# Scores with keys on partitions in a graph attention kernel: no probability transposes, two maximum groups, row sums on GpSimd

**Profiler page.** The page is one execution under the profiler, slowest core; times in us unless marked ns, Lnnn a source line. Parts: engine busy times, 40 slices in busy tenths (PEclk is TensorE's granted clock), DMA queues, the critical chain, the costliest instruction groups (busy, mean ns, idle before and its releaser), DMA issues.

```text
span 255.4 us, 3002 instructions; the slowest of 8 cores (252.6 to 255.4 us)
## 1 busy us (share of the span) xinstructions
PE 246.3 (96%) x1132; PEld 201.2 (79%) x1132; DVE 158.3 (62%) x277; ACT 112.6 (44%) x185; POOL 0.8 (0%) x7
## 2 busy tenths in 40 slices
PE   7399999999999999999999999999999999999994
PEld 7258888788888888888878888888888888888883
DVE  2857795598998979888798565524253725223304
ACT  2048463424255153351339879464646464213100
POOL 1000000000000000000000000000000000000000
PEclk9869999999999999999999999999999999999999
DMA  6999964006164553823490045814040000000004
GB/s 160 258 331 314 294 250 164 3 0 251 77 263 148 250 200 128 326 98 155 121 353 18 3 164 177 272 47 164 3 164 0 0 3 0 0 0 3 0 0 164
DMA packets 6877, 34.01 MB, mean 133 GB/s; under 512 B 848, under 2 KB 848, under 8 KB 3664
## 3 DMA queue, kind: packets, MB, share of 16 engines
q1 hardware_dynamic: 6864, 33.83, 37.9%
HBM read 32.77 MB, written 1.05 MB: 132 GB/s over the span
## 4 chain that ended last, share of the span: by engine, by line
PE 93%; DMA 3%; SPq 1%; DVE 1%; DVEq 0%; issue 0%
PE acc L249 42%; PE work L249 42%; PE work L359 5%; DMA scores<-items 3%; PE acc L282 3%; DVE rows L685 1%; PE work L300 1%; SPq L216 1%; PE work L352 0%; PE acc L335 0%; DVEq L191 0%; SPq L197 0%; DVEq L684 0%
## 5 line engine op out<-in xcount | busy, mean ns | idle before, releaser
L249 PE MATMUL acc<-turned,parts 128*128 128x512 f32 x384 | 95.5, 399 | 0.0
L249 PE MATMUL work<-parts,hq 128*128 128x512 f32 x384 | 87.6, 390 | 0.0
L249 PEld LDWEIGHTS work<-parts,hq 128*128 128x128 f32 x384 | 72.1, 188 | 15.4 <-issue 0.5
L249 PEld LDWEIGHTS acc<-turned,parts 128*128 128x128 f32 x384 | 70.0, 188 | 13.9
L519 DVE TENSOR_TENSOR parts<-raw,parts 128x2048 fp32r<-128x2048 f32 (+2 forms) x24 | 40.9, 1711 | 12.6 <-ACT parts L422 12.6
L519 DVE TENSOR_TENSOR turned<-work,turned 128x512 fp32r<-128x512 f32 x32 | 21.9, 688 | 38.5 <-ACT turned L453 38.5
L485 ACT ACTIVATE penalty<-scores 128x512 f32<-128x512 f32 x32 | 20.3, 634 | 55.0 <-DVE scores L619 54.8
L453 ACT ACTIVATE turned<-work 128x512 fp32r<-128x512 f32 x32 | 18.9, 597 | 39.5 <-PE work L359 39.0
L422 ACT ACTIVATE parts<-raw 128x2048 fp32r<-128x2048 f32 (+2 forms) x24 | 34.4, 1441 | 0.3 <-DMA raw<-items 0.3
L619 DVE SCALAR_TENSOR_TENSOR scores<-work,c_col,rows 128x512 f32<-128x512 f32 x32 | 23.9, 748 | 11.6 <-PE work L249 11.6
L444 ACT ACTIVATE scores<-scores,neg_max 128x512 f32<-128x512 f32 x32 | 22.9, 716 | 0.2 <-DVE neg_max L637 0.2
(11 more groups left out here) (57 smaller groups left out, 109.1 us busy)
## 6 DMA issues: line engine op xcount, KB each, us to landing
raw<-items SPq DMA_DIRECT2D x17, 1024.0 KB, 7.7
rows<-adj_chunks SPq DMA_DIRECT2D x8, 1024.0 KB, 6.1
scores<-items SPq DMA_DIRECT2D x6, 512.0 KB, 10.4
rows<-x SPq DMA_DIRECT2D x4, 256.0 KB, 3.9
rows<-x SPq DMA_DIRECT2D x1, 1024.0 KB, 6.6
out<-rows SPq DMA_DIRECT2D x4, 256.0 KB, 2.2
scores<-items SPq DMA_DIRECT2D x2, 256.0 KB, 9.0
raw<-items SPq DMA_DIRECT2D x1, 512.0 KB, 6.7
```

The lines of the kernel that those rows point to most:

```text
L249: last = nc.tensor.matmul(bank, w(a), m(b), start=start and n == 0, stop=stop and n == len(PARTS) - 1)
```

**Starting point.**

| | before |
|---|---|
| median of 3 runs, us | 257.17 (257.13 to 257.42) |
| span of the profiled execution, slowest core, us | 255.4 |
| TensorE busy, share of the span | 246.3 us, 96% |
| VectorE busy | 158.3 us, 62% |
| ScalarE busy | 112.6 us, 44% |
| GpSimd busy | 0.8 us, 0% |
| chain that ended last: TensorE / DMA | 93% / 3% |

**Reference program.**

```
h = maximum(layernorm(x), 0)                    # x: 4096 x 512
q = h @ Wq.T + bq
k = key @ Wk.T + bk
v = value @ Wv.T + bv                           # key, value: 4096 x 512
scores = (q @ k.T) / sqrt(4096)                 # 4096 x 4096
adj_scores = scores * adj                       # adj is 0 or 1
adj_scores = where(abs(adj_scores) < 1e-05, -1e9, adj_scores)
prob = softmax(adj_scores, axis=-1)
out = x + (prob @ v) @ Wm.T + bm
```

**Patch.** The scores are computed with keys on partitions: the key part is the stationary operand, and the 512 rows of the core stream. The unit is now a *pair* of 128-key blocks in a two-bank PSUM tile (128 x 1024), 16 pairs in all. The row constant, which now lies along the free axis, is written into the PSUM tile ahead (`seed`), and the products add to it. The mask is made by two ScalarE operations (`steepen`: magnitude, then a steep Relu) and one VectorE operation, and scores are kept negated. The row maximum becomes a running elementwise minimum over pairs (`lower`), joined and spread over partitions by small transposes; it is taken for the first 11 pairs and used for them (the first group), then for all 16 and used for the last 5. Before pair 11 is added, the accumulated output and sums of the first group are scaled by the exponent of the difference of the two (the fade). VectorE subtracts the minimum from a pair (`shift`), ScalarE takes the exponent of the pair, and its parts go to TensorE without a transpose. GpSimd adds the exponents up. All of the product of Wv and Wm is made in the head, three quarters of it unsplit, and the second loads of these weights are gone. Keys and values are split in halves of 128 x 1024.

```
+PAIRS = N // P // 2
+FIRST = 11
...
-                def turn(j):
-                    bank = work_free(USE_TURN + j)
-                    pe.wait_ge(exped, T * (j // SUBS + 1))
-                    for t in range(T):
-                        last = nc.tensor.transpose(bank[:, t * P:(t + 1) * P], scores[:, t, j * P:(j + 1) * P], ident[:, :])
...
-                    nc.scalar.activation(turned[:, j % SUBS, 0, :], work[(USE_TURN + j) % 4][:, :], ACT.Copy).then_inc(p_hi, 1)
...
-                    less_hi(turned[:, j % SUBS, 1, :], p_lo, work[(USE_TURN + j) % 4][:, :], turned[:, j % SUBS, 0, :])
...
+        def steep_of(g):
+            if g < PAIRS - 3:
...
+                def m_product(k):
+                    for d in range(KC):
+                        cut = slice(k * D + d * P, k * D + (d + 1) * P)
                         if k < UNSPLIT:
+                            nc.tensor.matmul(bank(4 + d), raw_item(WV)[:, cut], raw_item(WM)[:, k * D:(k + 1) * D],
+                                             start=k == 0, stop=False)
...
+                def score_pair(g):
+                    c = g // 2
+                    item_ready(pe, KEY0 + c, 1)
+                    pe.wait_ge(seeded, g + 1)
+                    for half in range(2):
+                        s = (2 * g + half) % SUBS
                         for k in range(KC):
+                            if g == 0 and half == 0:
                                 pe.wait_ge(qk_hi, k + 1)
                                 pe.wait_ge(qk_lo, k + 1)
+                            last = three(duo[g % 2][:, half, :], lambda a: item_part(KEY0 + c, a, k)[:, s * P:(s + 1) * P],
+                                         lambda b: hq[:, k, b, :], False, k == KC - 1, seeds=True)
+                    last.then_inc(pair_ready, 1)
...
+                for g in range(PAIRS):
+                    score_pair(g)
+                    if g == 5:
+                        pe.wait_ge(bias_parts, 1)
+                        nc.tensor.matmul(bank(5), ones[:, :], sums[:, 1, :], start=True, stop=True).then_inc(bias_ready, 1)
+                    if g == FIRST + 1:
+                        turn_low(1, 6, scores[:, 2 * PAIRS - 2, :])
+                    if g == FIRST + 2:
+                        spread_low(1, 4, scores[:, 2 * PAIRS - 1, :])
...
+                pe.wait_ge(scored, PAIRS - 1)
+                pe.wait_ge(bias_added, 1)
+                for g in range(PAIRS):
+                    pair_here(g)
...
+                        last = block_times_values(2 * g + b, a, g == 0 and b == 0, whole and b == 1, g >= FIRST)
...
+                    if g == 6:
+                        pe.wait_ge(scored, PAIRS)
+                        turn_low(2, 2, scores[:, 0, :])
+                    if g == 7:
+                        spread_low(2, 1, scores[:, 1, :])
+                    if g == PAIRS - 2:
+                        pe.wait_ge(sum_joined, 1)
+                        for t in range(T):
+                            last = nc.tensor.matmul(bank(3)[:, t:t + 1], scores[:, 2, t * P:(t + 1) * P], ones[:, 0:1], start=True, stop=True)
+                        last.then_inc(sum_turned, 1)
...
+                def seed(g):
+                    if g >= 2:
+                        act.wait_ge(scored, g - 1)
+                    nc.scalar.activation(duo[g % 2][:, :, :], both(row_bc[:, :]), ACT.Copy).then_inc(seeded, 1)
+                def steepen(g):
+                    act.wait_ge(scored, g + 1)
+                    if g >= 2:
+                        act.wait_ge(masked, g - 1)
+                    nc.scalar.activation(steep_of(g), pair_of(g), ACT.Abs).then_inc(abs_done, 1)
+                    act.wait_ge(abs_done, g + 1)
+                    nc.scalar.activation(steep_of(g), steep_of(g), ACT.Relu, bias=steep_bias[:, :], scale=-STEEP).then_inc(steep, 1)
+                def exp_pair(g):
+                    act.wait_ge(shifted, g + 1)
+                    nc.scalar.activation(pair_of(g), pair_of(g), ACT.Exp, scale=-1.0 / SCORE_DIV).then_inc(exped, 1)
+                def prob_hi(g):
+                    act.wait_ge(exped, g + 1)
...
+                    nc.scalar.activation(slot_of(g, 0), pair_of(g), ACT.Copy).then_inc(p_hi, 1)
...
+                for g in range(PAIRS - 1):
+                    if g + 2 < PAIRS:
+                        seed(g + 2)
+                    steepen(g)
+                    if g == FIRST + 2:
+                        exp_pair(0)
+                        prob_hi(0)
+                    if g == FIRST + 3:
+                        exp_pair(1)
+                    split_hi(KEY0 + 2 + g // 2, g % 2)
+                for g in range(PAIRS):
+                    if g + 1 < PAIRS:
+                        prob_hi(g + 1)
+                    if g + 2 < PAIRS:
+                        exp_pair(g + 2)
+                    if g == 0:
+                        split_hi(KEY0 + 2 + (PAIRS - 1) // 2, 1)
+                    if g == 2:
+                        steepen(PAIRS - 1)
+                    if g + 4 < PAIRS:
+                        split_hi(VAL0 + 2 + g // 2, g % 2)
...
+                    nc.vector.tensor_tensor(pair_of(g), duo[g % 2][:, :, :], rows[:, c % 2, 2 * (g % 2):2 * (g % 2) + 2, :],
+                                            ALU.mult).then_inc(scored, 1)
...
+                    dve.wait_ge(steep, g + 1)
+                    nc.vector.scalar_tensor_tensor(out=pair_of(g), in0=steep_of(g), scalar=PENALTY, in1=pair_of(g),
+                                                   op0=ALU.min, op1=ALU.subtract).then_inc(masked, 1)
...
+                    nc.vector.tensor_tensor(lowest[:, :, :], lowest[:, :, :], pair_of(g), ALU.min).then_inc(low_done, 1)
...
+                    nc.vector.tensor_tensor(pair_of(g), pair_of(g), both(bank(4 if first else 1)), ALU.subtract).then_inc(shifted, 1)
...
+                for g in range(PAIRS):
+                    with_adj(g)
+                    if g == FIRST + 1:
+                        low_of_rows(1, 6, scores[:, 2 * PAIRS - 1, :])
+                    if g == FIRST + 2:
+                        shift(0)
+                    if g == FIRST + 3:
+                        shift(1)
+                        prob_lo(0)
+                    if g == FIRST + 4:
+                        shift(2)
+                        prob_lo(1)
+                    if 1 <= g <= FIRST + 2:
+                        mask(g - 1)
+                        if g <= FIRST + 1:
+                            lower(g - 1)
+                    if g == FIRST:
+                        join_low(FIRST - 1, scores[:, 2 * PAIRS - 2, :])
+                    if g < KC:
+                        bias_from_wm(g)
...
+                    split_lo(KEY0 + 2 + g // 2, g % 2)
+                for g in range(1, PAIRS):
+                    if g + 2 < PAIRS:
+                        shift(g + 2)
+                    if g + 1 < PAIRS:
+                        prob_lo(g + 1)
+                    if g - 1 + 4 < PAIRS:
+                        split_lo(VAL0 + 2 + (g - 1) // 2, (g - 1) % 2)
+                    if g <= 4:
+                        lower(FIRST + g)
+                        if g <= 3:
+                            mask(FIRST + 1 + g)
+                    if g == 4:
+                        dve.wait_ge(summed, 1)
+                        join_low(PAIRS - 1, scores[:, 0, :])
...
+                    if g == FIRST - 1:
+                        dve.wait_ge(fade_ready, 1)
+                        for d in range(KC):
+                            dve.wait_ge(first_done, d + 1)
+                            nc.vector.tensor_tensor(bank(ATT[d]), bank(ATT[d]), row_bc[:, :], ALU.mult).then_inc(faded, 1)
+                    if g == PAIRS - 2:
+                        dve.wait_ge(summed, PAIRS)
+                        nc.vector.tensor_tensor(scores[:, 2, :], sums[:, 0, :], sums[:, 1, :], ALU.add).then_inc(sum_joined, 1)
...
+                        nc.gpsimd.tensor_copy(sums[:, :, :], pair_of(0)).then_inc(summed, 1)
...
+                    pool.wait_ge(summed, g)
+                    nc.gpsimd.tensor_tensor(sums[:, :, :], sums[:, :, :], pair_of(g), ALU.add).then_inc(summed, 1)
...
-        chunks = adj[mine].reshape(T, P, C, CHUNK).transpose(2, 1, 0, 3).reshape(C * P, T * CHUNK)
+        chunks = adj[mine].reshape(ROWS, C, SUBS, P).transpose(1, 3, 2, 0).reshape(C * P, SUBS * ROWS)
```

More of the change, by code:

```diff
@@ L37 @@
 C = N // CHUNK
-UNITS = C * T
 SUBS = CHUNK // P
-J = C * SUBS
+PAIRS = N // P // 2
+FIRST = 11
 ITEM = KC * CHUNK
-WM, WV = (0, 12), (1, 13)
-WQ, WK, KEY0 = 2, 3, 4
-VAL0 = KEY0 + C + 2
+HALF = ITEM // 2
+WM, WV, WQ, WK, KEY0 = 0, 1, 2, 3, 4
+VAL0 = KEY0 + C
 ITEMS = VAL0 + C
[L46 to L55, removed]
+UNSPLIT = 3
 RAW = 2
@@ L60 @@
 PARTS = ((0, 0), (0, 1), (1, 0))
[L61 to L74, removed]
+SPLITS = [(i, k) for k in range(UNSPLIT, KC) for i in (WM, WV)]
+SPLITS += [(i, k) for i in (WQ, WK) for k in range(KC)]
+SPLITS += [(i, half) for i in range(KEY0, ITEMS) for half in range(2)]
```

(159 more changed lines are left out.)

433 lines of the change are left out of this document (169 added, 264 removed).

**After the run.** The kernel now needs 11.3% more time.

The changed kernel takes 286.25 us (285.57 to 286.52) against 257.15 us: 1.1129 times the time before, 95% interval 1.1104 to 1.1153. The predicted range ended at 267.

The account below looks back on a forecast made before the run. TensorE was taken to bound the kernel where the change acts: 257.2 - 19.5 + 1.5 + 15 + 4 + 1.5 = 259.7 us, called 259 for slight ScalarE overlap, 8 in 10 between 250 and 267.

Parts of the forecast that it names:

- Removed from TensorE's path, 19.5 us of transposes and half a weights' product: TensorE's path: 32 probability transposes, 14 us, and 24 products of the weights' second half, 5.5 us, go; together 19.5 us.
- A serial round in the score stage of two VectorE and four ScalarE operations, 6.6 us, 15 us in all: Score stage: adjacency product, seed, steepening, copy and split wait in turn, 6.6 us against TensorE's 5.44; some 13 rounds, 15 us.
- GpSimd's sums have a whole pair's time each and should not show: GpSimd's row sums: each has a whole pair's time, so no time was added for them.
- Five VectorE operations a pair at the start of the value stage, 6.1 us, and late first probabilities: 4 us: Start of the value stage: five VectorE operations a pair take 6.1 us and first probabilities come late; 4 us added.
- The second group's transposes and the fade on the accumulators: 1.5 us: The second group's transposes and the fade on the accumulators were claimed to add 1.5 us.
- 1.5 us for the head: Head: eight more whole products and one more ScalarE copy take back part of the saving, 1.5 us allowed.
- Rounds at TensorE's 5.44 us, ending near 243 us, as the way to the other side: Score stage: VectorE and ScalarE rounds run shorter, TensorE still bounds, kernel near 243 us; faster by over 0.2% given 0.34.

**Why the prediction was wrong.**

The kernel was forecast 2 us slower, for the right reason in one stage, and came out 29 us slower, because the other stage's cost was left out. The main cause of the miss, and one of two causes of about equal size of the measured 29 us, is that GpSimd's row sums shut VectorE out of the value stage: with those sums cut to 8 of 512 columns the kernel took 272.81 us in place of 286.25, and with the reload of x also issued later 262.20 us against 280.27 with the full sums, so they cost 13 to 18 us. The other is the serial round in the score stage, which the forecast had: with ScalarE's split put ahead of the seed alone the kernel took 268.23 us. With the sums cut, the reload later and the split first it took 245.86 us: these three cost 40.4 us, and the rest of the change gained 11.3.

- *Removed from TensorE's path, 19.5 us of transposes and half a weights' product.* Right. With the three obstacles taken away (small sums, later reload, split first) the score stage took 89.0 us, where the stage before less the half product is 95.1 - 5.5 = 89.6, and the value stage 89.0, where the stage before less the transposes, with the forecast's 1.5 us for the second group, is 101.1 - 14 + 1.5 = 88.6.
- *A serial round in the score stage of two VectorE and four ScalarE operations, 6.6 us, 15 us in all.* Right in the mechanism: the round measured 6.58 us, and with the split first it fell to 5.45 us and the stage from 103.75 to 89.0. That the stage agrees so well with the forecast's terms, 95.1 - 5.5 + 15 = 104.6, is in part luck. TensorE was ahead at first and waited only 6.0 us for seeds; another 2.8 us went to the wait for the first group's minimum, which the forecast did not have, and 3.5 us to the first probabilities, which it had counted in the 4 us of the value stage.
- *GpSimd's sums have a whole pair's time each and should not show.* This is the step that failed. Their time was judged by the wait for their result; what they did was to hold up another engine. VectorE's minimum took 3.41 us in place of 1.24 whenever it followed GpSimd's addition, and always ended one length (1.08 us) after it: 2.32 us with half of GpSimd's columns, 1.24 with 8. VectorE was busy 97.35 us in the value stage, 68.70 for the same operations with the small sums. The idle engine was not free. The Trainium skill's page "SBUF — State Buffer", section "Who interferes with whom", has this rule (DVE is VectorE): "A DVE instruction with two SBUF inputs contends with a GpSimd instruction that reads SBUF". Its section "Terms" says that the pair of ports that the two engines share is held for the full instruction, and that the loser "fully blocks". This case's traces agree with both: behind GpSimd's addition 3.41 us with both inputs in SBUF, ending one length after it at every size of the addition, and 1.21 us in the middle of one with one input in PSUM.
- *Five VectorE operations a pair at the start of the value stage, 6.1 us, and late first probabilities: 4 us.* Mis-sized. The round was 5.70 us with the small sums and 7.87 with the full ones. And the forecast took no account of what waits for the last mask: the reload of x, with the values of pairs 8 and 9 behind it in the same program, after which TensorE stood for 6.49 us. With the reload two loads later the kernel took 280.27 us in place of 286.25, and with the small sums 262.20 in place of 272.81. Together the value stage was forecast at 101.1 - 14 + 4 + 1.5 = 92.6 us and took 115.4; without the two it took 90.7.
- *The second group's transposes and the fade on the accumulators: 1.5 us.* Too little while GpSimd's sums were whole: TensorE waited 1.18 us for the second minimum and 3.24 us for the fade, which stood behind a bias on x that GpSimd's addition had held up (2.83 us for 0.70), and its next products ran at a granted clock of 0.50, the level of 1.2 GHz (nine took 4.18 us). With the small sums neither wait is left.
- *1.5 us for the head.* Mis-sized: 6.3 us. The traces show where. The first product with Wq starts at 26.70 us for 22.34 before, after weights' pieces that TensorE still awaited at 18.4 us. The new loading order brings all of the weights in 256 KB pieces, where most came in 512 KB before, four of them ahead of x; in the window from 10 to 20 us the core received 195 GB/s where it had 321. Another 1.3 us is a wait for the first low part of the keys' factor, behind the copy of the row constant and two seeds; some 0.6 us more is spread over the products between. No run isolates these; the cause of the slower loads stays open.
- *Rounds at TensorE's 5.44 us, ending near 243 us, as the way to the other side.* It did not come about by itself, but 245.86 us is what the three edits gave, with the row sums left out and a head over 6 us longer, for which the forecast had 1.5.

The terms miss 22.8 us in the value stage and 4.8 in the head and give 0.8 too much in the score stage: 26.8 together, against 286.25 - 259.7 = 26.6.

**What to carry to other kernels.**

Work that is moved to an idle GpSimd is priced by what VectorE does at the same time: list VectorE's operations with both inputs in SBUF in that stretch, and charge each that is issued while GpSimd reads SBUF with what is left of GpSimd's operation. Where engines with programs of their own wait for one another in a loop, add up the operations that follow one another around the loop, over all engines; a split that does not depend on the round's data belongs ahead of the work that does. And a load behind a wait in the issuing program is as late as that wait, so look what else stands behind it.

**What the hardware showed that was not expected.**

- GpSimd's additions and VectorE's operations with both inputs in SBUF (here all TENSOR_TENSOR) lock each other out by whole instructions, both ways: with 8 columns GpSimd's addition took 0.22 us when VectorE was between operations and 1.17 us when one was running. The time held up shows as a longer operation and not as idle time: the operations that kept VectorE busy for 97.35 us in the value stage took 68.70 with the small sums.
- After TensorE's wait of 6.49 us the granted clock was 0.57 over the next 3.83 us, most of them at the lower level of 1.2 GHz, and nine products took that long; from 208.60 to 210.83 us it was 1.00, the level of 2.4 GHz, and nine products took 2.23 us. That stall so cost more than its length, but not every wait did: after three of 2.2 us the next nine products took 3.72, 2.29 and 2.33 us. The granted clock over the value stage was 0.93, and 0.98 with the small sums and the later reload; the same 400 instructions of TensorE were busy 96.98 us in the one and 90.66 in the other.
